# Eight tiles of the last pass over the adjacency matrix, loaded and multiplied during the pass before it

### Which function is being tuned?

```python
def _L2_gnn_ref(x, L_tilde, weights, bias):
    T_prev = x
    out = T_prev @ weights[0]
    T_curr = L_tilde @ x                       # a pass over adj
    out = out + T_curr @ weights[1]
    for k in range(2, K + 1):                  # K = 3: two more passes
        T_next = 2.0 * (L_tilde @ T_curr) - T_prev
        out = out + T_next @ weights[k]
        T_prev, T_curr = (T_curr, T_next)
    return out + bias

def _L3_gnn_ref(x, adj_matrix, W, b):
    ...                                        # d_is = (row sums of adj + 1) ** -0.5
    h = x @ W + b
    out = jnp.maximum((d_is[:, None] * a * d_is[None, :]) @ h, 0.0)
    return out

h = relu(layernorm(x)); x = x + L0(h, adj)     # adj @ (adj.T @ e)
h = relu(layernorm(x)); x = x + adj @ h        # pass 0
h = relu(layernorm(x)); x = x + L2(h, adj)     # passes 1, 2, 3
h = relu(layernorm(x)); x = x + L3(h, adj)     # pass 4
```

### Which lines change?

While pass 3 works on its last two row blocks (1 and 0), it also loads four tiles of row block 4 of pass 4 in each of them, and multiplies each at once with the features of pass 4 into the open bank of that row block's dual products. Such a tile has a step of its own, behind every second of the block's first eight own products. The tiles are those whose features (of row blocks 3 and 2) are ready when the row block begins. They are used once and have no own product in pass 3; pass 4 then no longer loads them, so its last row block has 8 tiles in place of 16. The other edits keep the plan's bookkeeping in line with steps that hold only such a tile.

```diff
--- before.py
+++ after.py
@@ -56,6 +56,7 @@
 NORM, MAKE, WEIGH = 3, 4, 5
 READY = [9, 3, 3, 8, None]
 WEIGHED = (0, 3)
+EARLY_FROM, EARLY_EVERY = 2, 2
 
 
 class Plan:
@@ -81,11 +82,17 @@
                                                 done.index(k // PER_ROW) if k // PER_ROW in done else 0, k))
             for m in order:
                 left = len(cols[m])
+                step = len(self.step_tile)
+                some = []
+                if p + 2 == PASSES and order.index(m) >= EARLY_FROM:
+                    some = [x for x in reversed(range(COLS)) if x not in covered[p + 1, order[0]]
+                            and x // PER_ROW != order[0] and ready.get((p + 1, x // PER_ROW), 1 << 30) <= step]
+                early = {x: k for x, k in zip(range(left - EARLY_EVERY, 0, -EARLY_EVERY), some)}
                 for k in cols[m]:
                     while ready[p, k // PER_ROW] > len(self.step_tile):
                         self.step_tile.append(None)
                     step, n = len(self.step_tile), len(self.tiles)
-                    end = step + left - 1
+                    end = step + left - 1 + sum(x < left for x in early)
                     fed = 1 << 30
                     if p + 1 < PASSES and k // PER_ROW != m:
                         fed = ready.get((p + 1, k // PER_ROW), fed)
@@ -93,7 +100,7 @@
                         fed = end + READY[p]
                     dual = p + 1 < PASSES and fed <= step + LAG[p]
                     if dual and m == order[-1]:
-                        fed = max(fed, end + READY[p] - left)
+                        fed = max(fed, step + READY[p] - 1)
                     self.step_tile.append(n)
                     self.tiles.append((p, m, k, dual))
                     self.first_own.setdefault((p, m), n)
@@ -102,6 +109,12 @@
                         covered[p + 1, m].add(k)
                         self.duals_in.setdefault(max(step, fed), []).append(n)
                     left -= 1
+                    if left in early:
+                        self.duals_in.setdefault(len(self.step_tile), []).append(len(self.tiles))
+                        self.step_tile.append(None)
+                        self.tiles.append((p, order[0], early[left], True))
+                        covered[p + 1, order[0]].add(early[left])
+                step = self.step_tile.index(self.last_own[p, m])
                 self.row_no[p, m] = len(self.rows)
                 self.end_step[p, m] = step
                 self.ended[step] = len(self.rows)
@@ -150,7 +163,7 @@
 
     def used_no(self, n):
 
-        return self.dual_no.get(n, self.own_no[n])
+        return self.dual_no[n] if n in self.dual_no else self.own_no[n]
 
     def row_at(self, step, delay, *passes):
 
@@ -641,6 +654,8 @@
                 for n in plan.duals_in.get(s, []):
                     p, m, k, _ = plan.tiles[n]
                     row = (p + 1, m)
+                    if n not in plan.own_no:
+                        pe.wait_ge(whole_in[slot(n)], 16 * (n // SLOTS + 1))
                     pe.wait_ge(rows_ready, features_no(p + 1, k // PER_ROW))
                     first, last_one = plan.first_dual[row] == n, plan.last_dual[row] == n
                     if first:
```

### Where does the old version spend its time?

How to read it: one execution, slowest core, us unless ns; L and a number is a source line. 1 busy time by engine, 2 the same in 40 slices (tenths; PEclk the granted TensorE clock), 3 DMA queues, 4 the chain that set the end, 5 groups by cost and what they waited for, 6 DMA issues and landing times.

```text
span 1552.3 us, 17963 instructions
## 1 busy us (share of the span) xinstructions
PE 1485.6 (96%) x7901; PEld 632.2 (41%) x7901; DVE 379.7 (24%) x383; ACT 256.7 (17%) x510; POOL 84.4 (5%) x67
## 2 busy tenths in 40 slices
PE   6998989989898989999999999999999999999996
PEld 3554545545454655323333333333333333333331
DVE  5683443434344332311101100000100021100210
ACT  2233324333333435000000000000000000000000
POOL 2300000000000004600000000000000000000000
PEclk9999999999999999999999999999999999999999
DMA  9897998979798989999999977779798845788997
GB/s 329 318 398 295 414 361 335 381 311 403 296 397 315 361 331 394 421 421 420 420 421 400 328 317 291 291 296 388 264 349 293 289 156 235 295 333 348 385 419 307
DMA packets 103218, 532.66 MB, mean 343 GB/s; under 512 B 19389, under 2 KB 19429, under 8 KB 55269
## 3 DMA queue, kind: packets, MB, share of 16 engines
q1 hardware_dynamic: 96052, 529.84, 87.1%
q10 hardware_dynamic: 7088, 1.67, 0.5%
HBM read 425.32 MB, written 106.17 MB: 342 GB/s over the span
## 4 chain that ended last, share of the span: by engine, by line
PE 81%; DMA 14%; ACT 1%; POOL 1%; DVE 1%; issue 0%; SPq 0%; ACTq 0%; POOLq 0%; DVEq 0%
PE turned L465 30%; PE acc L465 29%; PE t_acc L476 10%; PE turned L491 9%; DMA raw<-in_adj_dram 9%; DMA over_last<-adj_t 5%; ACT staged L676 1%; PE t_acc L606 1%; POOL rstd L981 1%; DMA w_in<-in_L_gnn_W_i_dram 0%; PE turned L632 0%; PE turned L638 0%; PE t_rows L616 0%; PE acc L517 0%; POOL E L998 0%
## 5 line engine op out<-in xcount | busy, mean ns | idle before, releaser
L676 ACT ACTIVATE staged<-turned 128x512 f32<-128x512 f32 x400 | 204.2, 615 | 275.0 <-PE turned L491 270.7
L809 DVE TENSOR_REDUCE deg_part<-raw 128x4 f32<-128x3072 f32 (+1 forms) x70 | 222.7, 3197 | 82.8 <-DMA raw<-in_adj_dram 82.8
L476 PE MATMUL t_acc<-raw,E 128*64 128x384 f32 (+1 forms) x1120 | 200.3, 504 | 28.1 <-DMA raw<-in_adj_dram 27.9
L491 PEld LDWEIGHTS turned<-ident,raw 128*128 128x128 f32 x1600 | 173.8, 140 | 42.6 <-issue 40.2
L491 PE MATMUL turned<-ident,raw 128*128 128x128 f32 x1600 | 190.7, 275 | 0.0
L465 PE MATMUL acc<-staged,t_cur 128*64 128x512 f32 x800 | 186.9, 601 | 2.7 <-ACT t_cur L713 1.5
L465 PE MATMUL turned<-over_last,C 128*64 128x512 f32 x680 | 153.4, 593 | 0.0
L476 PEld LDWEIGHTS t_acc<-raw,E 128*64 128x64 f32 x1120 | 82.6, 145 | 143.8 <-issue 90.5
L465 PE MATMUL turned<-over_last,R 128*64 128x512 f32 x568 | 130.4, 595 | 4.1 <-DMA over_last<-adj_t 4.1
L465 PE MATMUL acc<-over_last,R 128*64 128x512 f32 x504 | 115.3, 595 | 4.6 <-DMA over_last<-adj_t 3.3
L981 POOL TENSOR_TENSOR rstd<-rstd,minus_half 128x8 f32<-128x8 f32 (+1 forms) x30 | 43.8, 1461 | 1349.7 <-DVE rstd L800 1349.7
(11 more groups left out here) (125 smaller groups left out, 760.4 us busy)
## 6 DMA issues: line engine op xcount, KB each, us to landing
over_last<-adj_t SPq DMA_DIRECT2D x203, 1024.0 KB, 12.3
raw<-in_adj_dram SPq DMA_DIRECT2D x60, 1536.0 KB, 13.7
adj_t<-staged SPq DMA_DIRECT2D x60, 1536.0 KB, 12.7
staged<-adj_t SPq DMA_DIRECT2D x80, 1024.0 KB, 10.7
over_wide<-adj_t SPq DMA_DIRECT2D x21, 1024.0 KB, 10.3
raw<-in_adj_dram SPq DMA_DIRECT2D x10, 1024.0 KB, 10.3
adj_t<-staged SPq DMA_DIRECT2D x10, 1024.0 KB, 10.3
out_dram<-sq ACTq DMA_DIRECT2D x5, 256.0 KB, 30.4
```

The lines of the kernel that those rows point to most:

```text
L476: last = nc.tensor.matmul(t_acc[h * D:(h + 1) * D, 0:columns], E[:, m * SUB + a, :], raw_of(g, m)[:, a, h * columns:(h + 1) * columns], st ...
L491: last = nc.tensor.transpose(turned[q % TURN_BANKS][:, a * P:(a + 1) * P], raw_of(g, u // 2 * 2 + b)[:, sub, c * P:(c + 1) * P], ident[:, :])
L676: nc.scalar.activation(staged_of(g, u)[:, i * B:(i + 1) * B], turned[q % TURN_BANKS][:, :], ACT.Copy) \
L809: nc.vector.tensor_reduce(deg_part[:, of(m), g], raw_of(g, m), AX.X, ALU.add).then_inc(deg_summed, 1)
```

### How long did it take before?

| What | Value |
|---|---|
| Median of 3 runs | 1551.16 us (1549.36 to 1553.0) |
| The profiled execution: its own time | 1554.13 us |
| The profiled execution: span | 1552.3 us, 17963 instructions |
| Mean granted TensorE clock | 0.987 of full speed |
| TensorE (PE) busy | 1485.6 us, 96% of the span, 7901 instructions |
| VectorE (DVE) busy | 379.7 us, 24% |
| ScalarE (ACT) busy | 256.7 us, 17% |
| Hardware DMA queue q1 | 529.84 MB, 87.1% of the 16 DMA engines' span |
| Chain that ended last | PE 81%, DMA 14% |

### Did it help?

New time over old: 0.9962, so close to no change.

| | kernel before | changed kernel |
|---|---|---|
| Median time, 6 runs each on one chip | 1551.99 us | 1545.99 us |
| Lowest to highest | 1549.36 to 1554.26 us | 1544.88 to 1546.66 us |
| Profiled execution: own time / span | 1554.13 / 1552.3 us | 1546.28 / 1544.4 us |

The ratio of the times is 0.9962 with a 95% interval of 0.9949 to 0.9974: the changed kernel is faster by 6.0 us, 0.38% (4.0 to 7.9 us by the interval). The forecast was 1546.5 us.

A forecast was written before the change was run, and what follows sets the result against it. TensorE was taken to bound the passes and loads only the end; row block 1's tiles give 3.1 us and row block 0's 1.5 us, so 4.6 us off 1551.16 makes 1546.5 us, range 1544.3 to 1550.2 us.

The forecast's parts named there:

- The bound and where it turns: TensorE bounds the passes; only the last pass's end, without dual products, is load-bound: 1.73 us per product, 2.5 us per load.
- The price of a moved tile: A tile moved out of the final stretch saves 2.5 us of loading for 1.73 us of product, 0.77 us net.
- The ceiling: Eight moved tiles give 6.2 us at most, just the 6.3 us TensorE waits for loads at the end.
- The value of the tiles in row block 0: These four mostly come behind the last DMA rest, so they add half of the remainder, 1.5 us.
- The long rest of the DMA engines: At 1350 to 1370 us (share 0.24) slots hold tiles waiting for dual products, so the rest isn't free for more loads.
- The other side: Moved tiles arrive late, each costing 1 to 2 us, some 10 us in all: 1556 us; slower by over 0.2%: chance 0.08.

### Why was the prediction right, and which of its steps were not?

The main cause of the measured 6.0 us is that the last pass no longer runs out of loaded tiles. Before, its last ten products ("starved" below; one product is a tile's 8 matmul instructions) each began when their tile landed; with the change one does. With only half of each of the last 16 tiles loaded, the kernel before lost 7.9 us of its time (8.4 us from the end of pass 3's third row block on), and the changed kernel, from that point on, only 1.2 us. With the half loads in both, the changed kernel took 0.6 us more over that stretch, 208.9 us for 208.3. So the change has taken nearly all that was to be had at the end, and has gained nothing elsewhere in that stretch.

**The bound and where it turns: right.** The prediction said that TensorE bounds the passes, that only the end is bound by loads, and that the change moves load from there to a stretch where dual products make TensorE the slower side. In the kernel before, PE was busy for 20.00 of 20 us in the windows from 1250 to 1510 us, and the granted clock was 1.00 in them.

**The price of a moved tile: too small, 0.77 us for 0.86 us.** The prediction divided 1024 KB by the 421 GB/s that all queues move together and got 2.5 us. The tiles got 405 GB/s, as the output was being stored beside them (417 GB/s where none was), and landed 2.58 us apart.

**The ceiling: too small, 6.3 us for 8.4 us.** The prediction added up the idle times in the list of waits. Each starved product also lasted 1.94 us in place of 1.72 us, since its tail was not covered by the next one, and this part is counted as busy. With the last loads halved the kernel before took 8.4 us less from the end of the third row block on, which is that whole cost. The Trainium skill (TensorE: Matmul & The Clock Gate, Step-by-step: what each phase is for) says that one matmul's drain is hidden under the next one's fill and that a lone matmul can't hide it. The trace agrees, with 0.22 us for each product that stood alone.

**The value of the tiles in row block 0: this step failed.** The prediction gave the four tiles in row block 1 their full 3.1 us and those in row block 0 half of the remainder, 1.5 us, because they come behind the last stretch in which the slots keep the DMA engines waiting. With the four tiles in row block 1 alone the kernel took 0.9981 of the time before, and with four tiles in row block 0 alone 0.9981 again, with five starved products left in both. By the times alone the second gain lies anywhere from 1.4 to 4.3 us; the traces are sharper. From the end of the third row block on, the gains were 4.1 and 3.1 us, and the second includes a new wait of 0.7 us. What the prediction overlooked is a stretch behind the last long rest, 90 to 120 us from there, in which the slots still held the loads back a little. The DMA engines moved 363 GB/s in it before and 365 GB/s with row block 1's tiles alone, but 411 GB/s with row block 0's alone and 414 GB/s in the changed kernel. The likely reason, argued and not tested by itself, is that a tile that is used once holds its slot for one product only, while the others hold theirs until their second product.

**The long rest of the DMA engines: not needed for the gain.** The prediction said that the rests, in which the slots hold loads back, are not free for more loads. The rest in row block 1 did become shorter with tiles moved there (44 GB/s before, 101 to 104 GB/s with them, over its 20 us). With tiles in row block 0 alone it stayed (48 GB/s), and that kernel still gained 3.1 us in the traces.

**The other side: did not happen.** The prediction feared that the moved tiles would arrive late, 1 to 2 us each. No moved tile made PE wait. The one new wait, 0.7 us, has another origin: in the step in which the turned features of a finished row block are multiplied by weights, an own product used to stand between the turning and that multiplication and to cover ScalarE's copy (0.6 us). A step that holds only a moved tile has no own product, and its product stands behind. With row block 1's tiles alone the wait is absent. This reason is read from the order of the instructions; no run moved that product back.

The sum, in the traces: ten starved products cost 8.4 us, of which 1.2 us are left, and about 0.6 us is the new wait, so 8.4 - 1.2 - 0.6 = 6.6 us from the end of the third row block on, where 6.7 us were read, and 6.0 us by the medians. The forecast of 4.6 us was short by its two prices and by row block 0. All three errors made it too small, and the unforeseen wait of about 0.6 us took some of that back, so the forecast came a little closer to the measured 6.0 us than its steps deserved. At 2.58 - 1.72 = 0.86 us a tile, eight tiles give 6.9 us; four gave 4.1 us, and the other four 3.7 us with the new wait added back, so this price is itself 0.3 to 0.7 us short for four tiles, for a reason that stays open.

### What carries over to other kernels?

Where a kernel is bound by compute for most of its length and by loads at its end, work that is ready early and costs more loading than computing is best done in the compute-bound part; its worth per piece is about its load time less its compute time, both taken as the spacing of starts in the starved stretch, until the starved stretch is used up. Price a starved stretch by the spacing of starts against the spacing in a full stream, not by the listed idle time, and take the load's rate from its own queue. Where buffers are held for a second use, pieces used once give theirs back at once; in this kernel the loads flowed faster with such pieces among them (411 to 414 GB/s for 363), not slower. Compare traces at equal distance from a common mark: at fixed times, a shift of a few us shows as a change in a window.

### What did the runs show of the hardware?

A product of 8 matmul instructions took 1.72 us in a stream and 1.94 us when it stood alone; ten such tails were about a quarter of the cost of the starved end. Storing the output in packets of about 250 B took 6.2% of the DMA engines' time for 0.28 MB of 8.40 MB in 20 us; the tiles beside it got 405 GB/s and came every 2.58 us, where they got 417 GB/s without it.
